# Attention: the key mask of four steps in eight moves from TensorE to VectorE, and raw masks are fetched an item later

### What is the reference?

```
scores = jnp.einsum('bhqd,bhkd->bhqk', q, k) * inv_sqrt_d
scores = scores + attention_mask
scores = jnp.maximum(scores, jnp.finfo(scores.dtype).min)
w = jax.nn.softmax(scores.astype(jnp.float32), axis=-1).astype(q.dtype)
attn_output = jnp.einsum('bhqk,bhkd->bhqd', w, v)
a_scores = jnp.einsum('bhqd,bhkd->bhqk', q, a_k) * inv_sqrt_d
a_scores = jnp.tanh(gate) * jax.nn.softmax(a_scores.astype(jnp.float32), axis=-1).astype(q.dtype)
attn_output = attn_output + jnp.einsum('bhqk,bhkd->bhqd', a_scores, a_v)
```

### What was edited?

In steps 4 to 7 of items 0 to 5, `sk_tensor` leaves out the two mask matmuls; VectorE adds the bounded raw mask to bank 2 in place, and ScalarE's exponential waits for that. VectorE reads `mask_raw` longer, so its buffer comes free later: the raw key mask of item b + 1 is fetched, bounded and split during item b, where that of item b + 2 was before. Masks of items 0 and 1 are made ahead of the loop, as before.

```diff
+            MASKED = (4, 5, 6, 7)
...
-            def masks_sync(self, sp, b, par):
+            def mask_q_sync(self, sp, b, par):
                 sp.dma_start(mask_q_sb[:, par, :], mask_q[b]).then_inc(self.mask_in[par], 16)
-                sp.dma_start(mask_raw[:, par, :], mask_k[b]).then_inc(self.mask_in[par], 16)
+
+            def mask_k_sync(self, sp, b, par):
+                if b > 1:
+                    sp.wait_ge(self.mask_lo, b - 1)
+                    sp.wait_ge(self.masked, len(self.MASKED) * (b - 1))
+                sp.dma_start(mask_raw[:, par, :], mask_k[b]).then_inc(self.mask_k_in[par], 16)
...
                     if b > 0:
                         self.maxima_blocks_sync(sp, b, 1)
+                    if 0 < b < NSEQ - 1:
+                        self.mask_k_sync(sp, b + 1, 1 - par)
                     if front:
                         sp.wait_ge(self.sqread, 2 + 16 * (b + 1))
-                        sp.wait_ge(self.mask_lo, b + 1)
-                        self.masks_sync(sp, b + 2, par)
+                        self.mask_q_sync(sp, b + 2, par)
...
-            def sk_tensor(self, pe, b, par, g):
+            def sk_tensor(self, pe, b, par, g, whole):
...
-                for n, m in enumerate((mask_hi, mask_lo)):
+                for n, m in enumerate((mask_hi, mask_lo) if whole else ()):
                     pe.matmul(ps[:, 2, :].rearrange("p (t q) -> p t q", t=4), ident_r[:],
                               m[:, par, :].unsqueeze(1).to_broadcast([P, 4, TOK]), start=(n == 0), stop=False)
                 for a in range(2):
                     mm = pe.matmul(ps[:, 2 + a, :], KAT[:, par, g, a, :], QB[:, g, :, :].rearrange("p t q -> p (t q)"),
-                                   start=(a == 1), stop=True)
+                                   start=(a == 1 or not whole), stop=True)
...
-                        self.sk_tensor(pe, b, par, g)
+                        self.sk_tensor(pe, b, par, g, not front or g not in self.MASKED)
...
                         act.wait_ge(self.sk, 8 * b + g + 1)
+                        if front and g in self.MASKED:
+                            act.wait_ge(self.masked, len(self.MASKED) * b + self.MASKED.index(g) + 1)
...
                         if g == 7 and front:
                             self.turn_scalar(act, b + 2, par, [self.FKT0, self.FAT0])
-                            self.mask_scalar(act, b + 2, par)
+                        if g == 6 and 0 < b < NSEQ - 1:
+                            self.mask_scalar(act, b + 1, 1 - par)
...
+            def mask_vector(self, dve, b, par, g):
+
+                dve.wait_ge(self.mask_kept, b + 1)
+                dve.wait_ge(self.sk, 8 * b + g + 1)
+                bank = ps[:, 2, :].rearrange("p (t q) -> p t q", t=4)
+                dve.tensor_tensor(bank, bank, mask_raw[:, par, :].unsqueeze(1).to_broadcast([P, 4, TOK]), ALU.add
+                                  ).then_inc(self.masked, 1)
...
                     for m in range(8):
+                        if front and m in self.MASKED:
+                            self.mask_vector(dve, b, par, m)
                         if m == 4 and front:
                             self.x_vector(dve, b + 2)
...
                     split(0)
+                    if 0 < b < NSEQ - 1:
+                        self.bound_mask_gpsimd(pool, b + 1, 1 - par)
                     if front:
                         self.rope_gpsimd(pool, b + 2)
                         self.stack_gpsimd(pool, b + 2)
                     split(1)
-                    if front:
-                        self.bound_mask_gpsimd(pool, b + 2, par)
                     if stats_ahead:
                         self.norm.gpsimd(pool, b + 3)
-                    if front:
-                        self.mask_gpsimd(pool, b + 2, par)
+                    if 0 < b < NSEQ - 1:
+                        self.mask_gpsimd(pool, b + 1, 1 - par)
```

More of the change, by code:

```diff
@@ L858, in __init__ @@
                 self.mask_in = [sem("at_mask_in0"), sem("at_mask_in1")]
+                self.mask_k_in = [sem("at_mask_k_in0"), sem("at_mask_k_in1")]
+                self.masked = sem("at_masked")
                 self.mask_kept, self.mask_hi, self.mask_lo = sem("at_mask_kept"), sem("at_mask_hi"), sem("at_mask_lo")
@@ L926, in sync @@
                 sp.wait_ge(ffn0.res, 1 + NSEQ)
-                self.masks_sync(sp, 0, 0)
-                self.masks_sync(sp, 1, 1)
+                for b in range(2):
+                    self.mask_q_sync(sp, b, b)
+                    self.mask_k_sync(sp, b, b)
                 sp.wait_ge(self.setup, SETUP)
@@ L1339, in sq_vector @@
                 if k == 0:
-                    dve.wait_ge(self.mask_in[par], 32 * (b // 2 + 1) if isinstance(b, int) else 16 * (b - par) + 32)
+                    dve.wait_ge(self.mask_in[par], 16 * (b // 2 + 1))
                 dve.wait_ge(self.sq, 16 * b + k + 1)
@@ L1477, in bound_mask_gpsimd @@
             def bound_mask_gpsimd(self, pool, b, par):
-                pool.wait_ge(self.mask_in[par], 32 * (b // 2 + 1) if isinstance(b, int) else 16 * (b - par) + 32)
+                pool.wait_ge(self.mask_k_in[par], 16 * (b // 2 + 1))
                 settled(pool, passed)
```

### What does the profiler show before the change?

The page is one execution under the profiler, slowest core; times in us unless marked ns, Lnnn a source line. Parts: engine busy times, 40 slices in busy tenths (PEclk is TensorE's granted clock), DMA queues, the critical chain, the costliest instruction groups (busy, mean ns, idle before and its releaser), DMA issues.

```text
span 709.6 us, 13834 instructions
## 1 busy us (share of the span) xinstructions
PE 632.9 (89%) x5344; PEld 512.7 (72%) x5344; DVE 441.1 (62%) x1435; ACT 312.2 (44%) x607; POOL 187.4 (26%) x224
## 2 busy tenths in 40 slices
PE   2776679999999985689999999999949999999998
PEld 1222369999999974467777777777637888888887
DVE  6999954555555443556877968868534544555543
ACT  2111134444444424156575674765523444344442
POOL 7656450000000003204233252341122212332222
PEclk9999879999999997579999999999977999999999
DMA  5344210000000000011121121211200000000000
GB/s 192 97 149 123 62 59 2 1 1 1 1 1 0 2 15 19 7 34 47 38 73 48 46 73 40 53 44 51 57 24 1 8 9 1 8 9 8 8 9 8
DMA packets 20641, 25.36 MB, mean 36 GB/s; under 512 B 2528, under 2 KB 16224, under 8 KB 20320
## 3 DMA queue, kind: packets, MB, share of 16 engines
q1 hardware_dynamic: 20576, 24.47, 12.1%
HBM read 19.75 MB, written 1.05 MB: 29 GB/s over the span
## 4 chain that ended last, share of the span: by engine, by line
PE 64%; DVE 24%; ACT 4%; POOL 2%; issue 2%; DMA 2%; SPq 0%; DVEq 0%; ACTq 0%
PE ps L83 17%; PE ps L85 15%; PE ps L84 15%; PE ps L651 4%; DVE ps L1347 3%; PE ps L1087 3%; DVE xn_then_rope L1370 3%; DVE w_lo L227 3%; DVE mixed_t L377 3%; DVE z L369 3%; PE ps L1031 3%; PE ps L1048 2%; DVE row_max L1344 2%; PE ps L1068 2%; PE ps L1071 2%
## 5 line engine op out<-in xcount | busy, mean ns | idle before, releaser
L83 PE MATMUL ps<-w_hi,xt_hi 128*128 128x352 f32 (+4 forms) x368 | 133.1, 362 | 3.2 <-DVE xt_lo L484 1.9
L85 PE MATMUL ps<-w_hi,xt_lo 128*128 128x352 f32 (+4 forms) x368 | 127.3, 346 | 0.0
L84 PE MATMUL ps<-w_lo,xt_hi 128*128 128x352 f32 (+4 forms) x368 | 127.3, 346 | 0.0
L610 ACT ACTIVATE silu_gate<-ps 128x176 f32<-128x176 f32 (+1 forms) x168 | 56.6, 339 | 141.1 <-PE ps L85 140.8
L83 PE MATMUL ps<-w_hi,hidden_t_hi 128*128 128x256 f32 (+1 forms) x272 | 81.9, 301 | 0.0
L1267 ACT ACTIVATE probs<-ps 128x1024 f32<-128x1024 f32 x64 | 65.7, 1026 | 36.3 <-PE ps L1071 35.7
L83 PEld LDWEIGHTS ps<-w_hi,xt_hi 128*128 128x128 f32 x368 | 71.0, 193 | 11.0 <-DVE xt_lo L484 2.7
L1344 DVE TENSOR_REDUCE row_max<-ps 128x2 f32<-128x256 f32 x128 | 53.4, 417 | 39.3 <-PE ps L1048 38.7
L84 PE MATMUL ps<-w_lo,hidden_t_hi 128*128 128x256 f32 (+1 forms) x272 | 76.2, 280 | 0.0
L85 PE MATMUL ps<-w_hi,hidden_t_lo 128*128 128x256 f32 (+1 forms) x272 | 76.2, 280 | 0.0
L85 PEld LDWEIGHTS ps<-w_hi,xt_lo 128*128 128x128 f32 x368 | 71.0, 193 | 6.0
(11 more groups left out here) (170 smaller groups left out, 1292.8 us busy)
## 6 DMA issues: line engine op xcount, KB each, us to landing
w_raw<-in_w_ffn SPq DMA_DIRECT2D x32, 404.0 KB, 3.3
q_blocks<-q_t SPq DMA_DIRECT2D x64, 48.0 KB
toeplitz<-in_toep SPq DMA_DIRECT2D x16, 128.0 KB, 2.0
residual<-in_x SPq DMA_DIRECT2D x2, 512.0 KB, 4.5
ctx_t<-in_ctx_t SPq DMA_DIRECT2D x1, 1024.0 KB, 6.9
wa_raw<-in_w_attn SPq DMA_DIRECT2D x1, 1024.0 KB, 4.8
out<-residual SPq DMA_DIRECT2D x8, 128.0 KB, 1.7
mask_q<-in_mask_q SPq DMA_DIRECT2D x8, 64.0 KB, 2.3
```

Of the source, the lines that this page charges most:

```text
L83: pe.matmul(out, hi, w_hi, start=first, stop=False)
L84: pe.matmul(out, hi, w_lo, start=False, stop=False)
L85: return pe.matmul(out, lo, w_hi, start=False, stop=last)
L610: act.activation(self.silu_of(u), self.parts(u)[0], ACT.Silu).then_inc(self.silu, 1)
```

### How fast was the old version?

| what | value |
|---|---|
| median of 3 runs | 711.24 us (709.5 to 711.25) |
| profiled execution, its time | 711.51 us |
| profiled execution, its span | 709.6 us |
| busy share of the span | PE 89%, PE weight load 72%, DVE 62%, ACT 44%, POOL 26% |
| chain that ended last, by engine | PE 64%, DVE 24%, ACT 4%, POOL 2%, issue 2% |
| PE's first and last mask matmul (L1068) | 308.1 and 518.3 us |
| first mask matmul of items 1, 2 and 4 | 335.73, 364.26 and 421.29 us |
| mask_lo (L1487) x8, last one | 460 ns median, 479.54 us |
| mask pair on the chain, in item 3's steps 5 and 7 | 0.46 us each |

### What did the forecast say?

TensorE was taken to carry the chain of waits in steps 4 to 7 of an item, VectorE in steps 0 to 3. Waits for mask_lo were added: 711.2 + 11.6 + 0.7 = 723.5 us, range 718.5 to 728.5.

### Faster or slower?

The edit cost 3.0% of the run time.

The changed kernel takes 732.6 us (median of 4, 730.2 to 732.8) against 710.56 us before (median of 4): ratio 1.0304, 95% interval 1.0277 to 1.0331. It is 22.0 us slower; 12.3 us had been forecast, and the range ended at 728.5 us.

The account below looks back on a forecast made before the run.

Parts of the forecast that it names:

- TensorE waits about 2.9 us before items 2 to 5, 0.7 us before item 6: At item starts, the first step waits for mask_lo: 4 x 2.9 = 11.6 us, plus about 0.7 us before item 6.
- the sum: Whole kernel: 711.2 + 11.6 + 0.7 = 723.5 us, with near zero expected within steps 4 to 7.
- steps 4 to 7 come out near zero: Within steps 4 to 7, two mask pairs of about 0.46 us off the chain pay for the projection's 0.8 us wait.
- The delay of xa_lo: In step 4, VectorE's addition delays the exponential, so xa_lo ends at about 409.0 us instead of 407.06.
- Only step 4's addition has a price in the sum: In step 4 the addition makes the projection wait 0.8 us; mask pairs in steps 5 and 7 pay for it.
- The way to a faster kernel: Item starts' work in hand covers the mask_lo wait; two pairs leave six chains: 705.7 us; faster by over 0.3%: chance 0.04.

### Why was the prediction wrong?

The main cause of the slowdown was named rightly: mask_lo of an item is now made at the end of the item just before it, behind GpSimd's reciprocal square root, which waits for VectorE's variance; TensorE stands still before the first mask matmul. The weight split of GpSimd stands before it too: ahead of item 6, with no square root, TensorE waited 0.99 us instead of 2.77. With that order alone put right, so that mask_lo was made ahead of the weight split and the square root, and all else of the change kept, the kernel took 715.06 us instead of 732.6: 17.5 of the 22.0 us lay on this order. With the late masks alone and no addition on VectorE it took 728.41 us.

The forecast was 723.5 us, and the range 718.5 to 728.5 us missed the 732.6. Point by point:

- *TensorE waits about 2.9 us before items 2 to 5, 0.7 us before item 6, together 12.3 us.* The idle time was 4 x 2.77 + 0.99 = 12.1 us. The mechanism was right; that the size came out so close is in part luck, as two errors nearly cancel: TensorE arrived 0.67 us later in the item than before (28.22 us after the first exponential, 27.55 before), which the forecast had not allowed for, and the variance ended about 1.07 us later where 0.3 had been allowed.
- *The step that failed: the sum charged the wait with its idle time alone.* After three of the four long waits TensorE went on at half its granted clock (0.50 at once behind the wait ahead of item 2, 0.60 over the 4 us behind the one ahead of item 4, 0.83 and then 0.50 behind the one ahead of item 5), and step 0 took 4.2 to 4.9 us where it takes 2.97 at full clock. The wait's order cost 17.75 us between the first exponentials of items 0 and 7 (214.19 us, against 196.44 with mask_lo early); less 12.1 us idle, about 5.7 us are left for the half clock, an estimate by subtraction. TensorE's busy time for the same 5296 matmuls says 6.5 us (630.4 against 623.9 with mask_lo early). With mask_lo early the granted clock was 1.00 in stretches at the starts of items 2 to 6.
- *The second step that failed: steps 4 to 7 come out near zero, since two mask pairs of 0.46 us pay for a 0.8 us delay.* With the mask timely, the additions still cost 4.8 us (715.06 against 710.24). The delay of xa_lo, the low part of the split input that the projections read, was foreseen well: 15.06 us after the item's first exponential, against 15.0 predicted. Two things were not. The query-key projection lost 0.97 us instead of 0.8. The value projection lost another 0.56 us, because its PSUM bank is freed by VectorE's residual of the item before, which stands behind two row-maxima groups that had slid back by 2 us. With the residual moved ahead of them the kernel fell from 715.06 to 712.27 us. The 2.0 us that then still separate it from the kernel before were not taken apart further.
- *Only step 4's addition has a price in the sum, those of steps 5 to 7 hardly any.* Borne out in the main: with a timely mask and additions in steps 5 to 7 only, the kernel took 706.62 us, 0.46% faster than before. So the two mask pairs on the chain do come off, 0.70 us an item instead of 0.92; step 7's addition lies on the chain there and may have taken the rest, which no run shows.
- *The way to a faster kernel, that something covers the wait for mask_lo:* not what happened in the changed kernel, whose waits were not covered at all.

The half clock and the loss inside steps 4 to 7 are what the sum lacked. That the half clock follows from the wait is shown by its place, behind three of the four waits of 2.77 us and behind all four of 2.31 us in the kernel with late masks alone, and by its absence where the wait was taken away; why one of the waits of 2.77 us was not followed by it stays open.

### What carries over to other kernels?

When a value is made one stage later to free its buffer, look at which instruction stands just ahead of it on its engine: with an item to spare, a place behind a late wait is harmless; without one it becomes the start of the next item. A wait that leaves TensorE idle can cost more than its length: here the half clock added 5.7 to 6.5 us to 12.1 us of waiting, though not behind each wait, so price it as idle time and, at the upper end of the range, the next step at half clock. And when one engine takes over work, follow each of its later instructions to the buffer that it frees; additions in three steps still left a gain of 0.70 us an item, and a fourth, in the step where an exponential, a split and a bank release stood behind it, turned that into a loss of 0.91 us.

### What did the runs show of the hardware?

TensorE's granted clock fell after idle stretches as short as 2.31 us in one kernel and not after one of 2.77 us in another. A VectorE addition in place in PSUM over 128x512 float32 elements with a broadcast operand took 0.69 us (695 ns mean of 24), much as a multiplication from PSUM to SBUF of that shape (692 ns in the kernel before, 681 ns in the changed one, means of 6).
